# Key differences in chains of four pairs, and row sums taken beside the spread maxima

## What was changed

Even and odd pairs each have a bank pair of their own and so a chain of their own. Before, chains were two pairs long: pairs 4k and 4k+3 were seeded, the two between them used differences. Now pairs 8k and 8k+3 are seeded and six use differences; the restart without a seed at pair 24 stays only in an image's last block. The differences of all keys are formed from pair to pair, in a buffer (`TD`) of their own. The row sums of a block are made at pair 33 of the next block, next to the spread maxima and in the upper halves of their banks, copied by ScalarE after the last exponential, together with the placing of the maxima, which has moved behind that exponential too; the reciprocals and the output follow in the block after that. The last block of an image does two blocks' outputs. The widened maxima (`negm`) are half as wide.

```diff
@@ -59,7 +59,9 @@
 FOLD_AFTER = (2, 4, 6)
 NFOLD = len(FOLD_AFTER)
 NORMALIZE_AFTER = 15
-DIFF = CH // 2
+LATE_RECIPROCALS = 2
+LATE_NORMALIZE_AFTER = 5
+CHAIN = 8
 RECS = 8
 QK_TOP = 2.0 ** 14
 
@@ -152,10 +154,10 @@
         one16 = sb("one16", [P, P], F16)
         QM = sb("QM", [P, 2, CH], F16)
 
-        KD = sb("KD", [P, NCH * DIFF], F16)
+        KD = sb("KD", [P, (NCH // 2 + 1) * 2 * P + NCH // 2 * CH], F16)
         mxp = sb("mxp", [P, NQT, 2 * NCH])
         m4 = sb("m4", [P, NQT])
-        negm = sb("negm", [P, NQT, P], F16)
+        negm = sb("negm", [P, NQT, C], F16)
 
         accD = sb("accD", [P, 2, 2, 2 * CH])
         accS = accD[:, 0, 0, 0:CH]
@@ -170,6 +172,7 @@
 
         V = vals[:].rearrange("p (t h c) -> p t h c", h=2, c=C)
         T = E[:, 0, 0:4, :]
+        TD = E[:, 0, 4:8, :]
         gs = E[:, 1, 0:4, :]
         QH, QL, KH, KL = QQ[:, 0, :], QQ[:, 1, :], KK[:, 0, :], KK[:, 1, :]
 
@@ -299,24 +302,29 @@
 
         def by_difference(p):
 
-            return p in (2, 3) or p >= GP and p % GP in (1, 2)
+            return p in (2, 3) or p >= GP and p % CHAIN not in (0, 3)
 
         def difference_cols(chunk):
 
+            if chunk % 2:
+                return slice(0, CH)
             return slice(2 * P, 4 * P) if chunk == 0 else slice(P, 3 * P)
 
+        def kd_cols(chunk):
+
+            first = chunk // 2 * (2 * P + CH) + chunk % 2 * 2 * P
+            at = difference_cols(chunk)
+            return slice(first, first + at.stop - at.start)
+
         def is_seeded(j, p):
 
-            return p >= GP and not by_difference(p) and not (j and p == RESTART)
+            return p >= GP and not by_difference(p) and not (j == LASTS and p == RESTART)
 
...
@@ -608,7 +616,9 @@
                         fold_dumps(b, j - 1, FOLD_AFTER.index(g))
                     if j and g == 3:
                         fold_values(b, j - 1)
-                    if j and g == NORMALIZE_AFTER:
+                    if j >= 2 and g == LATE_NORMALIZE_AFTER:
+                        finish(b, j - 2)
+                    if j == LASTS and g == NORMALIZE_AFTER:
                         finish(b, j - 1)
 
             for b in range(B):
@@ -627,36 +637,30 @@
                     pool.wait_ge(hi_ready, n + 1)
                     nc.gpsimd.tensor_tensor(QL[:, cols], T[:, c % 4, :], QH[:, cols], ALU.subtract).then_inc(lo_ready, 1)
 
-                def difference(c, at, of_c, of):
-
-                    return nc.gpsimd.tensor_tensor(T[:, c % 4, at * P:(at + 1) * P], T[:, c % 4, at * P:(at + 1) * P],
-                                                   T[:, of_c % 4, of * P:(of + 1) * P], ALU.subtract)
-
                 def keys_and_differences(c, chunk):
 
                     n = 2 * NCH * b + c
+                    lower, upper = slice(0, 2 * P), slice(2 * P, CH)
                     pool.wait_ge(t_ready, n + 1)
                     pool.wait_ge(hi_ready, n + 1)
                     if chunk:
-                        difference(c, 1, c - 1, 3)
-                    if chunk == 1:
-                        difference(c - 1, 3, c - 1, 1).then_inc(diff_ready, 1)
-                    a = difference(c, 2, c, 0)
-                    if chunk:
-                        a.then_inc(diff_ready, 1)
-                    by_pair = "p (k i) -> p k i"
-                    own = slice(0, 2) if chunk == 0 else slice(0, 4, 3)
-                    cols = slice(chunk * CH, (chunk + 1) * CH)
-                    nc.gpsimd.tensor_tensor(KL[:, cols].rearrange(by_pair, k=GP)[:, own, :], T[:, c % 4, :].rearrange(by_pair, k=GP)[:, own, :],
-                                            KH[:, cols].rearrange(by_pair, k=GP)[:, own, :], ALU.subtract)
+                        nc.gpsimd.tensor_tensor(TD[:, c % 4, lower], T[:, c % 4, lower], T[:, (c - 1) % 4, upper], ALU.subtract)
+                    nc.gpsimd.tensor_tensor(TD[:, c % 4, upper], T[:, c % 4, upper], T[:, c % 4, lower], ALU.subtract
+                                            ).then_inc(diff_ready, 1)
+                    if chunk % 2 == 0:
+                        by_pair = "p (k i) -> p k i"
+                        own = slice(0, 2) if chunk == 0 else slice(0, 4, 3)
+                        cols = slice(chunk * CH, (chunk + 1) * CH)
+                        nc.gpsimd.tensor_tensor(KL[:, cols].rearrange(by_pair, k=GP)[:, own, :],
+                                                T[:, c % 4, :].rearrange(by_pair, k=GP)[:, own, :],
+                                                KH[:, cols].rearrange(by_pair, k=GP)[:, own, :], ALU.subtract)
 
                 def low_of_differences(c, chunk):
 
                     at = difference_cols(chunk)
                     cols = slice(chunk * CH + at.start, chunk * CH + at.stop)
                     pool.wait_ge(dh_ready, NCH * b + chunk + 1)
-                    nc.gpsimd.tensor_tensor(KL[:, cols], T[:, c % 4, at], KD[:, chunk * DIFF:(chunk + 1) * DIFF], ALU.subtract
-                                            ).then_inc(lo_ready, 1)
+                    nc.gpsimd.tensor_tensor(KL[:, cols], TD[:, c % 4, at], KD[:, kd_cols(chunk)], ALU.subtract).then_inc(lo_ready, 1)
 
                 for c, (which, chunk) in enumerate(QK_CHUNKS):
                     if which:
@@ -707,6 +711,13 @@
                 nc.scalar.activation(xst[:, j % 2, :], xst[:, j % 2, :], ACT.Identity, bias=prm[:, VB:VB + 1]
                                      ).then_inc(xst_biased, 1)
 
+            def copy_late_sums(n):
+                act.wait_ge(rs_ready, n + 1)
+                if n:
+                    act.wait_ge(rec_ready, RECS * n)
+                    act.wait_ge(norm_done, n)
+                nc.scalar.activation(fin, ps[:, S_BANK:S_BANK + 2, HCH:CH], ACT.Copy).then_inc(rs_copied, 1)
+
             def copy_row_sums(n, bank):
                 act.wait_ge(rs_ready, n + 1)
                 if n:
...
@@ -741,20 +752,25 @@
             def attend(b, j):
                 n = blk(b, j)
                 for p in range(NPAIR):
-                    if p == NPAIR - 1 and j + 1 < NBLK:
+                    if p == NPAIR - 1 and j == 0:
                         place_maxima(n + 1)
                     exponentials(n, p)
-                    if p == RESTART - 1 and j:
+                    if p == NPAIR - 1 and 0 < j < LASTS:
+                        act.wait_ge(rs_ready, n)
+                        place_maxima(n + 1)
+                        copy_late_sums(n - 1)
+                    if p == RESTART - 1 and j == LASTS:
                         copy_row_sums(n - 1, S_BANK)
+                    if p == NPAIR - 3 and j + 1 < NBLK:
+                        widen_maxima(n + 1)
                     if p + 2 < NPAIR and is_seeded(j, p + 2):
                         seed(b, j, p + 2)
                     if p == 1 and j:
                         move_pv(n - 1)
-                    if p == RESTART + 2 and j:
+                    if p == LATE_RECIPROCALS + 2 and j >= 2:
+                        add_bias(b, j - 2)
+                    if p == RESTART + 2 and j == LASTS:
                         add_bias(b, j - 1)
-                    if p == NPAIR - 3 and j + 1 < NBLK:
-                        widen_maxima(n + 1)
-
             def root(n):
                 act.wait_ge(var_ready, n + 1)
                 nc.scalar.activation(var[:, 1:2], var[:, 0:1], ACT.Sqrt).then_inc(root_ready, 1)
@@ -828,7 +844,7 @@
                                              bias=plus, scale=by).then_inc(t_ready, 1)
                         if i and before[0] == 1:
                             act.wait_ge(diff_ready, NCH * b + before[1] + 1)
-                            nc.scalar.activation(KD[:, before[1] * DIFF:(before[1] + 1) * DIFF], T[:, (i - 1) % 4, difference_cols(before[1])], ACT.Copy
+                            nc.scalar.activation(KD[:, kd_cols(before[1])], TD[:, (i - 1) % 4, difference_cols(before[1])], ACT.Copy
                                                  ).then_inc(dh_ready, 1)
                 place_maxima(blk(b, 0))
                 for j in range(NBLK):
@@ -1022,9 +1038,10 @@
                         reduce_halves(NVIS * (n + 1) + p + p // 8 + 1, p + p // 8 + 1)
                     if p == NPAIR - AHEAD - 1 and j + 1 < NBLK:
                         maxima(n + 1)
-                    if j:
-                        if RESTART <= p < RESTART + RECS:
-                            reciprocals(n - 1, p - RESTART)
+                    if j >= 2 and LATE_RECIPROCALS <= p < LATE_RECIPROCALS + RECS:
+                        reciprocals(n - 2, p - LATE_RECIPROCALS)
+                    if j == LASTS and RESTART <= p < RESTART + RECS:
+                        reciprocals(n - 1, p - RESTART)
                 if j == LASTS:
                     sums_out(b)
 
...
@@ -1221,6 +1238,15 @@
                         a = nc.tensor.matmul(ps[C * h:C * h + C, bank, HCH:CH], twice[:], pvc[:, r, h, :],
                                              start=(r == 0), stop=(r == parts[-1]), skip_group_check=True)
```

(28 more changed lines are left out.)

## The program it belongs to

```python
B, C, H, W = 2, 64, 96, 96
h = group_norm1(x, n1_g, n1_b)
f = dwconv(h, w3, b3) + dwconv(h, w5, b5) + dwconv(h, w7, b7)
g = sigmoid(conv1x1(f, gate_w, gate_b))
x = x + conv1x1(f * g, proj_w, proj_b)
h = group_norm1(x, n2_g, n2_b)
N = H * W                                                   # 9216
q = conv1x1(h, q_w, q_b).reshape(B, C, N).transpose(0, 2, 1)
k = conv1x1(h, k_w, k_b).reshape(B, C, N)
v = conv1x1(h, v_w, v_b).reshape(B, C, N).transpose(0, 2, 1)
attn = softmax(einsum('bnc,bcm->bnm', q, k) * C ** -0.5, axis=-1)
out = x + einsum('bnm,bmc->bnc', attn, v)
```

## Baseline

| | |
|---|---|
| profiled execution | 2642.42 us, its span 2640.7 us |
| TensorE busy | 2552.4 us (97%) |
| ScalarE busy | 2176.7 us (82%) |
| GpSimd busy | 2213.9 us (84%) |
| VectorE busy | 1972.6 us (75%) |
| exponentials (L691) | 1296, 1107 ns each, 1431.0 us |
| seeds (L738) | 542, 1028 ns each, 557.3 us |
| GpSimd's adds (L527) | 576, 2690 ns each |
| product with constants (L1157, `one`) | 424 |
| DMA, mean busy share of the 16 engines in most slices of the loop | 0.8 |

### Profiler output for the unedited kernel

The page is one execution under the profiler, slowest core; times in us unless marked ns, Lnnn a source line. Parts: engine busy times, 40 slices in busy tenths (PEclk is TensorE's granted clock), DMA queues, the critical chain, the costliest instruction groups (busy, mean ns, idle before and its releaser), DMA issues.

```text
span 2640.7 us, 82914 instructions
## 1 busy us (share of the span) xinstructions
PE 2552.4 (97%) x34700; PEld 1426.2 (54%) x34700; DVE 1972.6 (75%) x3096; ACT 2176.7 (82%) x2198; POOL 2213.9 (84%) x1563
## 2 busy tenths in 40 slices
PE   7899999999999999999988999999999999999998
PEld 4356555555555555555434655555555555555553
DVE  5587777777777777777558777777777777777764
ACT  4478888888888888888867888888888888888887
POOL 1458989999899999999865799999999999999996
PEclk9999999999999999999999999999999999999999
DMA  6238888888888888888601788888888888888881
GB/s 207 54 73 170 182 182 182 182 182 182 182 181 183 183 181 182 182 182 184 135 6 37 149 179 177 177 177 177 179 179 179 179 178 178 179 174 180 179 168 29
DMA packets 144867, 424.43 MB, mean 161 GB/s; under 512 B 20072, under 2 KB 46184, under 8 KB 144112
## 3 DMA queue, kind: packets, MB, share of 16 engines
q0 software_dynamic: 107712, 374.39, 69.4%
q1 hardware_dynamic: 36784, 44.75, 6.1%
HBM read 16.41 MB, written 9.44 MB: 10 GB/s over the span
## 4 chain that ended last, share of the span: by engine, by line
PE 84%; ACT 6%; issue 4%; DVE 3%; POOL 2%; DMA 1%; ACTq 0%; POOLq 0%; SPq 0%; DVEq 0%
PE ps L1168 38%; PE ps L1157 31%; PE ps L1177 10%; ACT arena L691 4%; DVE mxp L950 2%; PE ps L1327 2%; POOL arena L527 1%; PE ps L1236 1%; ACT negm L722 1%; PE ps L1221 1%; PE ps L1355 1%; PE ps L1370 1%; ACT ps L738 1%; DMA accD<-arena 1%; PE ps L1415 0%
## 5 line engine op out<-in xcount | busy, mean ns | idle before, releaser
L958 DVE TENSOR_REDUCE mxp<-ps 128x1 f32<-128x512 f32 x2448 | 1689.1, 691 | 499.3 <-PE ps L1177 403.4
L691 ACT ACTIVATE arena<-ps,bnd 128x1024 f32<-128x1024 f32 x1296 | 1431.0, 1107 | 262.0 <-PE ps L1157 239.1
L527 POOL TENSOR_TENSOR arena<-arena 128x1024 f32<-128x1024 f32 x576 | 1549.7, 2690 | 107.1 <-ACT arena L691 99.9
L1168 PE MATMUL ps<-arena,vals 64*64 64x512 f32 x10368 | 1521.5, 590 | 0.0
L1177 PE MATMUL ps<-arena,QM 64*64 64x512 f16 x5184 | 987.7, 378 | 15.9 <-DVE mxp L950 8.9
L1157 PE MATMUL ps<-arena 64*64 64x512 f16 x10368 | 853.8, 378 | 21.3 <-ACT ps L738 6.2
L546 POOL DMA_DIRECT2D accD<-arena x544 | 647.6, 1190 | 3.0 <-DMA accD<-arena 1.8
L1168 PEld LDWEIGHTS ps<-arena,vals 64*64 64x64 f32 x10368 | 544.3, 133 | 145.4 <-issue 9.8
L738 ACT ACTIVATE ps<-arena 128x1024 f32<-128x1024 f16 x542 | 557.3, 1028 | 50.5 <-ACT arena L691 1.1
L1157 PEld LDWEIGHTS ps<-arena 64*64 64x64 f16 x10368 | 352.0, 106 | 436.6 <-issue 295.1
L1157 PE MATMUL ps<-arena,KD 64*64 64x512 f16 x5184 | 547.7, 376 | 0.3
(11 more groups left out here) (138 smaller groups left out, 888.9 us busy)
## 6 DMA issues: line engine op xcount, KB each, us to landing
accD<-arena POOLq DMA_DIRECT2D x612, 512.0 KB, 5.5
accD<-accD POOLq DMA_DIRECT2D x34, 512.0 KB, 6.9
arena<-arena POOLq DMA_DIRECT2D x68, 256.0 KB, 6.4
arena<-accD POOLq DMA_DIRECT2D x34, 512.0 KB, 8.8
arena<-arena SPq DMA_DIRECT2D x216, 64.0 KB, 2.5
arena<-in_x_rows SPq DMA_DIRECT2D x8, 816.0 KB, 9.8
f_scratch<-arena SPq DMA_DIRECT2D x32, 144.0 KB
f<-f_scratch SPq DMA_DIRECT2D x16, 288.0 KB, 4.7
```

The lines of the kernel that those rows point to most:

```text
L527: nc.gpsimd.tensor_tensor(accA[:, n % 2, :], accA[:, n % 2, :], E[:, 0, at:at + 2, :].rearrange("p s c -> p (s c)"), ALU.add).then_inc(add ...
L691: nc.scalar.activation(E[:, :, slot_of(n, p), :], ps[:, S_BANK + 2 * buf:S_BANK + 2 * buf + 2, :], ACT.Exp, scale=bnd[:, 6:7]).then_inc(e_ ...
L958: nc.vector.reduce_max(flat(mxp[:])[:, 2 * v + t:2 * v + t + 1], ps[:, MX_BANK + t, :], AX.X).then_inc(mx_free, 1)
L1168: a = nc.tensor.matmul(ps[C * t:C * t + C, ACC_BANK + r, :], V[rows, p, t, :], E[rows, t, slot_of(n, p), :], start=(p == 0), stop=(p == NP ...
```

## Expected

In the attention loop TensorE sets the pace and ScalarE holds it up at single points. Sum: 2643 - 68 (34 blocks) - 8 (two last blocks) + 4 (ahead of the loop) = 2571 us, range 2553 to 2602 us.

## Measured

Change in run time: -2.7%.

| | before | after |
|---|---|---|
| time, median | 2644.12 us (2640.99 to 2645.13, 4 runs) | 2571.95 us (2568.97 to 2573.39, 4 runs) |
| ratio | | 0.9728, 95% interval 0.9711 to 0.9744 |
| span of the profiled execution | 2640.7 us | 2570.7 us |
| ScalarE busy | 2176.7 us | 1928.2 us |
| seeds | 542 | 286 |

What follows compares the result with a forecast made beforehand.

Steps and rivals of the forecast that it cites:

- The forecast of the steady block: Attention loop, each of 34 blocks: net 2.0 us less from stops and restart, after what comes back at the block's end.
- the stops: TensorE's waits at the second of two successive seeds: 0.26 us each, six a block outside the restart, 1.6 us saved.
- the restart at pair 24: The restart's four pairs take 8.47 us, 1.6 us over the pace; that was to go.
- the block's end: Sums return here: about 0.85 us of products and some 0.3 us of scores waiting, 1.15 us back.
- The 34 blocks together: Steady blocks of the attention loop: net 2.0 us a block, 68 us less over 34 blocks.
- The last block of each image: Two last blocks, without maxima and nearer to ScalarE's limit: perhaps 4 us less each.
- Ahead of the loop: Wider differences of keys and copies on GpSimd and ScalarE: perhaps 4 us more in both images.
- GpSimd and the DMA queues: GpSimd 84% busy, queues near 0.8 in the loop: little room left, may keep part of the gain; no size given.
- The way to the other side: GpSimd falls behind, block-end wait fully exposed, 0.6 us or more over today's block: 2665 us; slower by over 0.2%: 0.03.

## Looking back

### Why the prediction was right, and the terms that were mis-sized

**The main cause.** The change saves 2.7% (2571.95 against 2644.12 us, ratio 0.9728 with an interval of 0.9711 to 0.9744), and it is the longer chains that save most of it: with them and the narrower widened maxima, and the row sums left where they were, the kernel took 2570.69 us. Of the 2.0 us that a block saves by the traces, the chains have 1.7 us, the narrower maxima 0.2 us and the moved sums 0.1 us. The chains gain because no two seeds (ScalarE's writes of the bound into PSUM) follow each other. Before, the seeds of pairs 4k and 4k+3 were always neighbours, and TensorE stopped for 0.25 us at the second of each two: four pairs took 7.14 us, and now take 6.89 us.

**How two neighbours stop TensorE.** Pair follows pair at 1.72 us on TensorE. With a seed behind it an exponential holds ScalarE for 2.15 to 2.17 us, so that the next exponential starts about 0.44 us late. That one is made good at once: the exponential after it still waits 0.17 us of the usual 0.61 us for its scores. The seed itself is in time too: in the kernel before the first seed of two ended at 986.03 us and its scores started at 986.35, 0.32 us later, and 0.19 us behind the maxima's product before them. The second ended at 988.18 (987.15 and 1.03 us), and its scores started at 988.33, only 0.15 us later, and 0.44 us behind the maxima's product: they waited for it. So the first seed had 0.17 us to spare (0.32 less 0.15). The second stands behind the exponential that is late, and is itself 0.43 us late; less the 0.17 us to spare that is 0.26 us, and its scores were 0.25 us later than those of the first. ScalarE's timeline of the kernel before, up to the second seed:

```profile
983.80 1.11 ACT L691 ACTIVATE arena<-ps,bnd 128x1024 f32<-128x1024 f32 x1 [0.61 <-PE ps L1157]
985.00 1.03 ACT L738 ACTIVATE ps<-arena 128x1024 f32<-128x1024 f16 x1
985.97 1.10 ACT L691 ACTIVATE arena<-ps,bnd 128x1024 f32<-128x1024 f32 x1
```

In some stretches TensorE mixes the maxima's products with the scores, and the scores then start 0.15 us behind a single seed too, without loss of pace (at most seeds of the kernel with the longer chains and the sums left in place); the time to spare is read where the maxima's product comes first.

**It is the neighbourhood and not the number.** With the same 286 seeds at adjacent pairs the kernel took 2599.5 us, and TensorE's stop was seen again at the second of each two (scores 0.44 us after the product before them, for 0.18 us). With 144 more seeds, none next to another, ScalarE was 133 us busier and the block as long as without them, 64.30 us (2574.43 us in all). So of the 248 us that ScalarE saves hardly any is in the time for its own sake.

**The forecast of the steady block** was 2.0 us less: 1.6 us by the stops, 1.6 us by the restart at pair 24 (whose scores had to wait until the row sums had left their bank), 1.15 us back at the block's end, where the sums are made now. Measured: six stops of 0.25 us, 1.5 us; pairs 21 to 25 from 8.47 to 6.89 us, 1.58 us; the block's end from 8.10 to 9.21 us, 1.11 us; in all 66.33 to 64.30 us, 2.03 us. The block's end was forecast as 0.85 us of products and 0.3 us of waiting for the copied sums. TensorE's timeline there shows 1.0 us and 0.2 us: the sums' first product starts at 936.62, the products with the values follow at 937.63, and the next block's first scores at 938.93, 0.1 us after ScalarE's copy of the sums has ended (938.83) and 0.2 us later than the usual 0.18 us behind the maxima's product:

```profile
936.37 0.32 PE L1216 MATMUL ps<-ident,negm 64*64 64x64 f16 x16
936.62 0.65 PE L1246 MATMUL ps<-arena,ones 128*64 128x256 f32 x4
937.10 0.60 PE L1238 MATMUL ps<-arena,twice 128*64 128x256 f32 x4
937.63 1.09 PE L1185 MATMUL ps<-arena,vals 64*64 64x512 f32 x8
938.54 0.39 PE L1194 MATMUL ps<-arena,QM 64*64 64x512 f16 x2
938.93 0.84 PE L1174 MATMUL ps<-arena 64*64 64x512 f16 x12
```

**What the sum hid: the share of the moved sums.** The forecast's terms give the move 0.45 us a block (1.6 less 1.15). That was wrong; it is worth 0.1 us or nothing. With the sums moved alone (and the narrower widened maxima) the kernel took 2638.64 us against 2643.74 us, 0.2%; on top of the longer chains the move brought nothing that can be measured (2571.95 against 2570.69 us; 0.08 us a block). Of the restart's 1.58 us, 0.17 us came from a seed ahead of it that held up the exponential which the sums wait for, and that goes with the longer chains. The move itself takes 1.41 us from one place and puts 1.33 us in another, 0.18 us more than the 1.15 us forecast. The block's end is only 1.11 us longer in all because the widened maxima are half as wide (0.41 for 0.61 us), which shortens it by 0.22 us by the traces; the forecast had this term at nothing, and no kernel had it alone. The two errors at the block's end cancelled in the total, so that the closeness of the 2.0 us is in part luck.

**The 34 blocks together** gave 65.0 us by the traces, where 68 us were forecast: the first block of each image gained 0.8 us and not 2.0, and three blocks lost 1.6 us (below).

**The last block of each image**, with fewer products for TensorE, was forecast at 4 us less and gave 4.8 and 5.0 us (61.1 and 61.4 to 56.3 us from its first exponential to its last). There seeds cost also for their number: four more, none next to another, made it 57.6 us.

**Ahead of the loop** the forecast was 4 us more by wider differences of keys. The trace has 4.9 us more (the first exponential at 166.3 for 163.8 us, and 87.9 for 85.6 us between the images), but this is not shown to be the change. The kernel with 144 more seeds is the same ahead of the loop, and has its first exponential at 163.4 us and 86.2 us between the images; the one with the sums moved alone, which has the old narrow differences, has 166.1 and 83.9 us. It stays open.

**GpSimd and the DMA queues**, which might have kept part of the gain, kept little. Three blocks of the first image took 1.0, 0.4 and 0.2 us longer than the others, in each of them most of it at pair 24, and in an earlier block the exponential of pair 24 is seen waiting for the accumulating DMA that frees its slot (ScalarE's timeline, pairs 23 and 24):

```profile
915.99 1.10 ACT L695 ACTIVATE arena<-ps,bnd 128x1024 f32<-128x1024 f32 x1
918.16 2.12 ACT L695 ACTIVATE arena<-ps,bnd 128x1024 f32<-128x1024 f32 x2 [1.08 <-DMA accD<-arena]
```

There the wait was made up for within a few pairs (64.31 us). All such waits of the exponentials came to 16.0 us, before to 22.3 us. The way to the other side, 2665 us through slots that come free late and copied sums that are fully exposed, would have needed such a loss in every block; GpSimd went from 84% to 87% busy and still had 50.9 us of idle time before its adds.

The sum of the traces: 65.0 us in 34 blocks and 9.8 us in the last two, less 4.9 us ahead of the loops, is 69.9 us, as the spans of the two profiled executions differ (2640.7 and 2570.7 us). The medians of the runs differ by 72.2 us.

### What to carry to other kernels

Where one engine sets the pace and another serves it, look at three numbers per step: the second's idle time (here 0.61 us), by how much an extra task makes its next step late (here 0.44 us), and how much earlier than needed the task's own result is there (here 0.17 us). A task that fits in by itself can stop the first engine when two come in a row, since the second starts late already; spread, they cost the steady block nothing here. When work is moved from one waiting place to another, set the whole stretch against the whole stretch at both places; here 1.41 us and 1.33 us cancelled. And run each part of a double change alone: a sum that comes out right says nothing of its terms. Here a third part, the narrower maxima, went along in both single runs, and its 0.22 us a block is more than the move of the sums brought.

### What the runs showed that I had not expected

A seed took 1.03 us and an exponential 1.11 us on average in all of these kernels, whether ScalarE was busy for 74% or for 84% of the span. The Trainium skill, "ScalarE: Activation LUTs", section "What ACT_TABLE_LOAD costs", has 186 ns and 0.833 ns an element for an instruction with immediate scale, 93 ns more for a pointer operand; an estimate by that page is 1.04 us for the seed and 1.13 us for the exponential with its scale in `bnd`, and the traces agree within 0.03 us (means of 1.026 to 1.028 and of 1.106 to 1.111 us).

TensorE's own busy share says nothing of this change: 97% at 2644 and at 2572 us. The time in which it loads weights is no better a guide here: the kernel before and the one with the longer chains alone have the same 34700 loads, and show 1426.2 and 1286.9 us of load time; the full change, at the same speed as the latter and with 128 loads fewer, shows 1520.0 us. The page of the profile of the chains alone:

```profile
PE 2497.8 (97%) x34700; PEld 1286.9 (50%) x34700; DVE 1980.9 (77%) x3096; ACT 1892.1 (74%) x1910; POOL 2225.3 (87%) x1553
```

The Trainium skill, "Perfetto Trace Analysis", section "Identifying the Most-Contended Engine", calls the matmul busy share a poor measure of how near a kernel is to its limit, since the instructions are pipelined. The trace agrees (97% in every one of these kernels, whose times go from 2570.69 to 2643.74 us). The starts of groups, 1.72 us from pair to pair, were the measure that worked.
